# Routing by chunks and halves, and another order of steps in the eight-bit feed-forward network

### Which function is being tuned?

```python
# layer 0 (16 experts, top 4); layer 3 is alike with 8 experts, top 2 and a guard of 1e-6 in the sum
xf = layernorm(x)
probs = softmax(xf @ gate_w.T)
top_w, top_idx = top_k(probs, TOP_K)
top_w = top_w / sum(top_w)
combine = zeros.at[rows, top_idx].set(top_w)      # one row of weights per token
...
# layer 2, the eight-bit network (128 -> 512 -> 128)
def act_quant_fake(x):
    scale = 127.0 / clip(max(abs(x), axis=-1), 1e-05)
    return clip(round(x * scale), -128, 127) / scale
h = layernorm(layernorm(x), ln1_g, ln1_b)
h = act_quant_fake(h) @ ternary(w1).T + b1
h = gelu(h)
h = layernorm(h, ln2_g, ln2_b)
h = act_quant_fake(h) @ ternary(w2).T + b2
x = x + h
```

### Which lines change?

In `route` the normalisation runs in four chunks of eight tiles on VectorE and GpSimd: the statistics of chunk c+1 are gathered before chunk c is applied, and GpSimd computes 1/sqrt for eight tiles at a time. TensorE and ScalarE still go by batches of two tiles, and the normalised tile still has two buffers of a batch each. The gate runs each step on two halves of sixteen tiles, one after the other, where it ran on all 32. In the eight-bit network the wide tile's maximum and what hangs on it are last in VectorE's body; the narrow tile's maximum, its scale and its rounding, and the output of the batch before, come ahead of them; GpSimd computes the narrow tile's 1/sqrt ahead of the wide tile's shift; ScalarE and TensorE take the narrow tile of batch n+2 (integers, transposes, first matmul) ahead of the wide tile of batch n. A wait on `low_b` in `bias` guards the hidden tile's buffer.

```diff
+    CHUNK, HALF = N // 4, N // 2
+        sb, _ = scratch(nc, ctx)
+        stats, mv = sb("r_stats", [P, N, 6]), sb("r_mv", [P, N, 2])
+        veps, rstd, minus_half = sb("r_veps", [P, N]), sb("r_rstd", [P, N]), sb("r_half", [P, CHUNK])
...
-            return column.unsqueeze(2).to_broadcast([P, N, E])
+            return column.unsqueeze(2).to_broadcast([P, HALF, E])
...
-            def gather(m, p):
-                for t in range(NT):
-                    dve.bn_stats(g.stats[p][:, t, :], tile_of(cfg.source, m, t)[:, 0, :]).then_inc(s.stats0, 1)
-                wait_apart(dve, s.stats0, NT * (m + 1))
-                for t in range(NT):
-                    dve.bn_aggr(g.mv[p][:, t, :], g.stats[p][:, t, :]).then_inc(s.mean0, 1)
-
-            def apply(m, p):
-                dve.wait_ge(s.rstd0, m + 1)
-                if not isinstance(m, int) or m > 1:
-                    dve.wait_ge(s.xt_full, m - 1)
-                for t in range(NT):
-                    dve.tensor_scalar(g.xn[p][:, t, :], tile_of(cfg.source, m, t)[:, 0, :], g.mv[p][:, t, 0:1],
-                                      g.rstd[p][:, t:t + 1], ALU.subtract, ALU.mult).then_inc(s.norm0, 1)
-
-            def prologue():
-                gather(0, 0)
-                gather(1, 1)
-                apply(0, 0)
-
-            def body(n, p):
-                if has(n, 1):
-                    apply(n + 1, 1 - p)
-                if has(n, 2):
-                    gather(n + 2, p)
-
-            per_batch(dve, prologue, body)
-
-            e, probs, w, c = gb.e[:, :, 0:E], gb.probs[:, :, 0:E], gb.w[:, :, 0:E], gb.c[:, :, 0:E]
-            dve.wait_ge(s.logits_ready, B)
-            dve.tensor_reduce(gb.nmax[:, :], e, AX_X, ALU.max, negate=True).then_inc(s.maxed, 1)
-            dve.wait_ge(s.maxed, 1)
-            dve.tensor_tensor(out=e, in0=e, in1=wide(gb.nmax[:, :]), op=ALU.add).then_inc(s.shifted, 1)
-            dve.wait_ge(s.exped, 1)
-            dve.tensor_reduce(gb.sum[:, :], e, AX_X, ALU.add).then_inc(s.summed, 1)
-            dve.wait_ge(s.summed, 1)
-            dve.reciprocal(gb.rsum[:, :], gb.sum[:, :]).then_inc(s.rsum, 1)
+            def gather(c):
+                for t in range(CHUNK * c, CHUNK * (c + 1)):
+                    dve.bn_stats(stats[:, t, :], cfg.source[:, t, :]).then_inc(s.stats0, 1)
+                dve.wait_ge(s.stats0, CHUNK * (c + 1))
+                for t in range(CHUNK * c, CHUNK * (c + 1)):
+                    dve.bn_aggr(mv[:, t, :], stats[:, t, :]).then_inc(s.mean0, 1)
+
+            def apply(c):
+                dve.wait_ge(s.rstd0, c + 1)
+                for t in range(CHUNK * c, CHUNK * (c + 1)):
+                    m = t // NT
+                    if t % NT == 0 and m > 1:
+                        dve.wait_ge(s.xt_full, m - 1)
+                    dve.tensor_scalar(g.xn[m % 2][:, t % NT, :], cfg.source[:, t, :], mv[:, t, 0:1], rstd[:, t:t + 1],
+                                      ALU.subtract, ALU.mult).then_inc(s.norm0, 1)
+
+            gather(0)
+            for c in range(1, N // CHUNK):
+                gather(c)
+                apply(c - 1)
+            apply(N // CHUNK - 1)
+
+            def half(x, h, n=None):
+                rows = x[:, HALF * h:HALF * (h + 1)]
+                return rows if n is None else x[:, HALF * h:HALF * (h + 1), 0:n]
+
...
+            for h in range(2):
+                dve.wait_ge(s.logits_ready, B // 2 * (h + 1))
+                dve.tensor_reduce(half(gb.nmax, h), half(gb.e, h, E), AX_X, ALU.max, negate=True).then_inc(s.maxed, 1)
+            for h in range(2):
+                dve.wait_ge(s.maxed, h + 1)
+                dve.tensor_tensor(out=half(gb.e, h, E), in0=half(gb.e, h, E), in1=wide(half(gb.nmax, h)), op=ALU.add
+                                  ).then_inc(s.shifted, 1)
+            for h in range(2):
+                dve.wait_ge(s.exped, h + 1)
+                dve.tensor_reduce(half(gb.sum, h), half(gb.e, h, E), AX_X, ALU.add).then_inc(s.summed, 1)
...
+            for h in range(2):
+                dve.wait_ge(s.split_c, h + 1)
+                dve.tensor_tensor(out=part[h][2], in0=half(rest, h), in1=part[h][1], op=ALU.subtract
+                                  ).then_inc(s.split_d, 1)
...
-            def rstd(m, p):
-                wait_apart(pool, s.mean0, NT * (m + 1))
-                pool.tensor_scalar(g.veps[p][:, :], g.mv[p][:, :, 1], EPS, None, ALU.add).then_inc(s.veps0, 1)
-                pool.wait_ge(s.veps0, m + 1)
-                pool.tensor_tensor(out=g.rstd[p][:, :], in0=g.veps[p][:, :], in1=g.minus_half[:, :],
-                                   op=ALU.pow).then_inc(s.rstd0, 1)
-
-            per_batch(pool, lambda: (rstd(0, 0), rstd(1, 1)), lambda n, p: has(n, 2) and rstd(n + 2, p))
+            pool.memset(minus_half[:, :], -0.5).then_inc(s.halves, 1)
+            pool.wait_ge(s.halves, 1)
+            for c in range(N // CHUNK):
+                at = slice(CHUNK * c, CHUNK * (c + 1))
+                pool.wait_ge(s.mean0, CHUNK * (c + 1))
+                pool.tensor_scalar(veps[:, at], mv[:, at, 1], EPS, None, ALU.add).then_inc(s.veps0, 1)
+                pool.wait_ge(s.veps0, c + 1)
+                pool.tensor_tensor(out=rstd[:, at], in0=veps[:, at], in1=minus_half[:, :], op=ALU.pow
+                                   ).then_inc(s.rstd0, 1)
...
-            act.wait_ge(s.shifted, 1)
-            act.activation(gb.e[:, :, 0:E], gb.e[:, :, 0:E], ACT.Exp).then_inc(s.exped, 1)
+            for h in range(2):
+                e = gb.e[:, HALF * h:HALF * (h + 1), 0:E]
+                act.wait_ge(s.shifted, h + 1)
+                act.activation(e, e, ACT.Exp).then_inc(s.exped, 1)
...
-                pe.wait_ge(s.split_d, 1)
                 for t in range(N):
+                    if t % HALF == 0:
+                        pe.wait_ge(s.split_d, t // HALF + 1)
                     mm = pe.transpose(PT[t // 8][0:3 * E, :].bitcast(BF16)[:, (t % 8) * P:(t % 8 + 1) * P],
...
@@ -2612,6 +2642,8 @@
                                       ALU.mult, ALU.add).then_inc(s.rounded_a, 1)
 
             def bias(m, p):
+                if has(m, -2):
+                    dve.wait_ge(s.low_b, m - 1)
                 for t in range(NT):
                     dve.wait_ge(s.hidden_full, NT * m + t + 1)
                     last = dve.scalar_tensor_tensor(out=hid[p][:, t, :], in0=HB[2 * p + t][:, :],
@@ -2658,20 +2690,23 @@
                 peak_h, guard_h, reciprocal_h, level_h = quantise_steps(dve, qb, g.quant_b, hid[p], p, n)
                 peak_x, guard_x, reciprocal_x, level_x = quantise_x(n + 2, p) if nxx else [lambda: None] * 4
                 gather_hidden(n, p)
+                centre_hidden(n, p)
                 gather_x()
-                centre_hidden(n, p)
                 centre_x()
                 if has(n, 1):
                     bias(n + 1, 1 - p)
                 scale_x()
+                peak_x()
+                guard_x()
                 if has(n, -1):
                     final(n - 1, 1 - p)
-                peak_x()
-                dve.wait_ge(s.shift_h, NT * (n + 1))
-                for step in (peak_h, guard_x, guard_h, reciprocal_x, reciprocal_h, level_x, level_h):
-                    step()
+                reciprocal_x()
+                level_x()
                 if nxx:
                     round_x(n + 2, p)
+                dve.wait_ge(s.shift_h, NT * (n + 1))
+                for step in (peak_h, guard_h, reciprocal_h, level_h):
+                    step()
 
             per_batch(dve, prologue, body, lambda: final(B - 1, 1))
 
@@ -2683,12 +2718,12 @@
                 pool.wait_ge(s.veps_h, n + 1)
                 pool.tensor_tensor(out=g.rstdh[:, :], in0=g.veps[2][:, :], in1=g.minus_half[:, :],
                                    op=ALU.pow).then_inc(s.rstd_h, 1)
+                if has(n, 2):
+                    ln_pool(pool, s, g, 0, n + 2, twice=True)
                 for t in range(NT):
                     pool.wait_ge(s.scaled_h, NT * n + t + 1)
                     pool.tensor_tensor(out=hid[p][:, t, :], in0=hid[p][:, t, :], in1=cfg.shift2,
                                        op=ALU.add).then_inc(s.shift_h, 1)
-                if has(n, 2):
-                    ln_pool(pool, s, g, 0, n + 2, twice=True)
                 wait_apart(pool, s.level_b, n + 1)
                 for t in range(NT):
                     pool.tensor_scalar(hid[p][:, t, :], hid[p][:, t, :], g.quant_b.scale[:, t:t + 1], ROUND,
@@ -2730,15 +2765,14 @@
                 scale_hidden(n, p)
                 if has(n, 1):
                     gelu(n + 1, 1 - p)
+                if has(n, 2):
+                    integers_x(n + 2, p)
+                    transposed_x(n + 2)
                 act.wait_ge(s.rounded_b, NT * (n + 1))
                 act.activation(ints_b, hid[p], ACT.Identity, bias=g.minus_round[:, :]).then_inc(s.low_b, 1)
-                if has(n, 2):
-                    integers_x(n + 2, p)
```

(102 more changed lines are left out.)

### Where does the old version spend its time?

One profiled execution on the slowest core, in us unless ns is written; L12 is line 12 of the kernel. 1 busy time (PEld: TensorE's weight loads), 2 busy tenths in 40 slices (PEclk: granted clock), 3 DMA queues, 4 the chain that ended last, 5 costly groups with the idle time before them and its releaser, 6 DMA issues. The chain is left out here.

```text
span 2678.8 us, 52921 instructions
## 1 busy us (share of the span) xinstructions
PE 1985.1 (74%) x17188; PEld 1295.8 (48%) x17188; DVE 1675.2 (63%) x4320; ACT 941.4 (35%) x1961; POOL 1006.0 (38%) x1781
## 2 busy tenths in 40 slices
PE   3898867739998677777857898887776122699856
PEld 1555544436665344444446566676443011476632
DVE  2666657654445465566523799736676666588659
ACT  0343423222221344444434344440132333455421
POOL 3343421020000377777754344462210455344310
PEclk9999978859998799999979799998788555699959
DMA  4000000000000010001000000000000000000000
GB/s 125 2 0 0 1 1 1 0 0 1 0 0 28 2 27 18 18 18 26 19 18 0 12 0 0 1 0 32 1 0 0 0 0 0 1 1 0 1 4 28
DMA packets 23690, 25.94 MB, mean 10 GB/s; under 512 B 4704, under 2 KB 19488, under 8 KB 23456
## 3 DMA queue, kind: packets, MB, share of 16 engines
q1 hardware_dynamic: 23584, 24.58, 3.6%
HBM read 13.04 MB, written 2.10 MB: 6 GB/s over the span
## 5 line engine op out<-in xcount | busy, mean ns | idle before, releaser
L987 DVE TENSOR_REDUCE negmax<-bank 128x2 f32<-128x512 f32 x256 | 164.5, 685 | 99.3 <-PE bank L1214 99.0
L1923 POOL TENSOR_TENSOR E<-E,recips 128x512 f32<-128x512 f32 x128 | 134.0, 1047 | 234.7 <-DVE recips L1882 234.5
L1075 POOL TENSOR_TENSOR prob<-prob 128x256 f32<-128x256 f32 x256 | 180.0, 735 | 0.0
L1135 ACT ACTIVATE prob<-bank 128x512 f32<-128x512 f32 x256 | 132.2, 602 | 120.8 <-PE bank L1237 120.8
L385 POOL TENSOR_SCALAR_AFFINE_SELECT prob<-prob 128x256 f32<-128x256 f32 x256 | 99.9, 409 | 198.1 <-ACT prob L426 198.1
L306 DVE TENSOR_REDUCE negmax<-bank 128x2 f32<-128x512 f32 (+1 forms) x192 | 122.9, 683 | 69.5 <-PE bank L487 69.5
L2066 PE MATMUL bank<-KX,xT 128*128 128x512 f32 x256 | 144.9, 651 | 20.5 <-ACT KX L1977 15.6
L160 POOL TENSOR_SCALAR veps<-mv 128x2 f32<-128x2 f32 x160 | 35.6, 222 | 322.2 <-DVE mv L191 319.8
L426 ACT ACTIVATE prob<-bank 128x384 f32<-128x384 f32 x256 | 106.3, 495 | 125.2 <-PE bank L513 125.2
L1069 POOL TENSOR_SCALAR_AFFINE_SELECT prob<-prob 128x256 f32<-128x256 f32 x256 | 99.3, 414 | 132.9 <-ACT prob L1135 128.8
L162 POOL TENSOR_TENSOR rstd<-veps,minus_half 128x2 f32<-128x2 f32 x192 | 137.3, 715 | 16.0
(11 more groups left out here) (345 smaller groups left out, 5287.9 us busy)
## 6 DMA issues: line engine op xcount, KB each, us to landing
shared<-recips SPq DMA_DIRECT2D x64, 128.0 KB, 3.2
out_x<-X SPq DMA_DIRECT2D x16, 128.0 KB, 1.8
row_tile<-in_rows SPq DMA_DIRECT2D x1, 1792.0 KB, 14.0
weights_first<-in_L_w SPq DMA_DIRECT2D x3, 512.0 KB, 5.8
sums<-Oraw SPq DMA_DIRECT2D x64, 16.0 KB, 1.7
ctxT<-in_ctxT SPq DMA_DIRECT2D x2, 256.0 KB, 9.8
weights_first<-in_L_w SPq DMA_DIRECT2D x2, 256.0 KB, 4.7
weights_second<-in_L_w SPq DMA_DIRECT2D x2, 256.0 KB, 2.8
```

What stands on the lines that cost most here:

```text
L987: dve.tensor_reduce(negmax[:, qt, :].rearrange("p (g j) -> p g j", g=G)[:, g0:g0 + 2, 2 * jp + odd], two_groups(bank), AX_X, ALU.max, nega ...
L1075: pool.tensor_tensor(out=exps[:, 0:T], in0=exps[:, 0:T], in1=exps[:, T:2 * T], op=ALU.add).then_inc(s.summed, 1)
L1135: act.activation(prob[h % (2 * HG)][:, 0:512], SC[h % HG][:, :], ACT.Exp, scale=cfg.scale).then_inc(s.exp_done, 1)
L1923: pool.tensor_tensor(out=by_head(E[u]), in0=by_head(E[u]), in1=recips[u][:, :].unsqueeze(2).to_broadcast([P, HU, TC]), op=ALU.mult).then_i ...
```

### How long did it take before?

| what | value |
|---|---|
| time, median of 3 | 2680.64 us (2678.05 to 2682.7) |
| the profiled execution's own time | 2680.8 us |
| its span in the trace | 2678.8 us |
| busy in the span: PE, DVE, ACT, POOL | 1985.1, 1675.2, 941.4, 1006.0 us |
| first routing: first gather at | 539.93 us |
| first routing: the gate's first step (maximum of the logits) at | 583.55 us |
| first routing: the gate's last step (rest of the split) at | 599.48 us, 0.69 us long |
| eight-bit network: one batch, wide maximum to wide maximum | 13.29 us |

### Did it help?

Change in run time: -1.6%.

The changed kernel takes 2631.58 us (median; 2628.65 to 2634.15) where the kernel before takes 2679.35 us in the same comparison: a ratio of 0.984, 95% interval 0.982 to 0.986, 47.8 us less: a gain of 1.6%, clear of the noise. The profiled execution's span is 2629.1 us (2678.8 us before).

The account below looks back on a forecast made before the run. Latency and order, where one in-order engine waits for another's short answer, were taken to bound the kernel, not throughput. Two routings at 22 us and the eight-bit network at 32 us sum to 54 us less: 2626 us, range 2606 to 2648.

Parts of the forecast that it names:

- The routing's term: Routing: VectorE's wait for rstd goes, normalisation some 34 us in place of 43.6, gate's halves about 1 us; two routings 22 us.
- TensorE's pace: Routing: the next limit, transposes and logits of a batch within about 1.4 to 1.5 us, 24 us for 16 batches.
- The two gathers of eight tiles ahead: Routing: two gathers of eight tiles stand ahead of TensorE's 16 batches, about 6 us.
- a tail and an allowance for stalls: Routing: a tail of about 2.8 us behind TensorE's batches, and 1 us for stalls, the normalised tile having only two buffers.
- The network's term: Eight-bit network: period from 13.29 us to 11.0, so 2.3 us less in some 14 periods, 32 us.
- VectorE's order, not the loop through GpSimd: Eight-bit network: the shift is finished 10.42 us into a 13.29 us period, so 2.87 us go to order on VectorE.
- VectorE's own work: Eight-bit network: VectorE waits 3.5 us in a period, so its own work is about 9.8 us.
- The feared case: Eight-bit network: work moved ahead delays the wide maximum, period grows to 15 us, its 27 us give about 2686 us.

### Why was the prediction right, and both of its terms were not?

The prediction said 2626 us (2606 to 2648), 54 us less; measured 2631.58 us, 47.8 us less. The direction holds, and so does what each part was to remove: VectorE's waits. That the sum came within 6 us of the measured time is luck. It was put together from 22 us of the two routings and 32 us of the eight-bit network, and each of these was mis-sized by 15 us or more, in opposite directions: with the changed routing alone the kernel took 2640.1 us against 2677.87 us, so routing gave 37.8 us, and the network gave 12.4 us in the traces (193.6 to 181.2 us over its 15 periods). The two errors nearly cancel.

**The main cause of the outcome: VectorE's wait for rstd in the routing is gone.** It is the larger part of the gain: the changed routing alone gave 37.8 us of the 47.8 us. Before, a batch's statistics were followed at once by the step that needs 1/sqrt of them (rstd) from GpSimd, and VectorE idled 1.2 to 1.4 us in a period of 2.7 us. Now the gathering of other tiles' statistics stands between. From the first gather to the last maximum of the logits the first routing took 43.6 us before and takes 26.2 us. With chunks of two tiles in place of eight, but a gather still ahead of each use, it took 24.0 us and the kernel 2626.42 us: the order gives it, not the chunk's size. The gate's halves gave 1.8 us in the first routing (16.6 to 14.8 us).

**The routing's term was too small.** The step that failed was TensorE's pace: a batch's transposes and logits, which follow one another within 1.4 us, were taken as a period of 1.4 to 1.5 us. Where VectorE now waits for TensorE, a batch takes 1.2 us: the next batch's transposes start before the logits' duration is over (557.95 against 557.20 + 0.91 = 558.11 us), so the time from the first to the last of one batch is not a period. Over 16 batches that is some 5 of the nearly 8 us by which the term of each routing fell short. The two gathers of eight tiles ahead were put at 6 us and measured 4.5 us (538.00 to 542.46). With the smaller terms, a tail and an allowance for stalls, the normalisation came out at 26.2 us in place of 34. TensorE's granted clock was as low as before in this stage (0.52 and 0.50 on average, 0.5 being 1.2 GHz, the lower of the two levels 1.2 and 2.4 GHz), so the clock is not the reason.

**The network's term was too large.** The prediction took 2.3 us from each period: 13.3 down to 11.0 us. It saw rightly that VectorE's order, not the loop through GpSimd, cost the 2.9 us ahead of the wide tile's maximum, and that VectorE's own work would be the bound. It failed in taking that work, 9.8 us per period, to keep its durations in another order: VectorE's busy time rose from 9.3 to 11.7 us per period. The new order puts the narrow tile's scale-and-shift (times rstd, plus a row of offsets) beside the instruction with which GpSimd adds such a row to the wide tile: the step takes 2.18 us instead of 0.61, and VectorE, now busy for 94% of the time (70% before), passes that on. The wide tile's centring grew too, from 1.38 to 1.72 us on average; no run takes that apart. The period fell to 12.41 us and not to 11.0. With the narrow tile's row read from PSUM instead of SBUF and all else equal the step took 0.60 us beside the same GpSimd shift, the period was 11.38 us and the kernel 2617.96 us, ratio 0.9775 to the kernel before. The 0.4 us that are left to 11.0 are less than the next collision costs: in that run a 128x2 step, the lower bound on the narrow tile's maximum, took 0.85 us instead of 0.17 and ended with GpSimd's shift. What the period would be without it, no run shows.

The Trainium skill states the rule on its page "SBUF — State Buffer", section "Who interferes with whom": a VectorE instruction with two inputs in SBUF contends with a GpSimd instruction that reads SBUF, through a read interface that they share. The runs agree: 2.18 us with both tensors in SBUF, 0.60 us with one in PSUM. In the changed kernel the slowed pair ended at 2124.46, 0.15 us after GpSimd's shift (2124.31). The bias, one of whose tensors lies in PSUM, keeps 1.41 us although GpSimd's shift starts beside it. In the run with the row in PSUM the narrow tile's maximum, with one input, kept its 0.42 us beside the shift.

**The feared case did not come.** The prediction named as its strongest way to end slower that work moved ahead of the wide tile's maximum would delay it behind TensorE and GpSimd, to a period of 15 us. The period is 12.41 us, and GpSimd's 1/sqrt for the narrow tile, now ahead of its shift of the wide tile, did not hold up the wide maximum: the shift is done 2.35 us before the maximum starts.

### What carries over to other kernels?

A request to another engine and the use of its answer should have other work of the waiting engine between them; here the work of one batch of two tiles was enough, and larger chunks added nothing. A new order also changes what runs side by side: before counting on old durations, look for VectorE instructions with two SBUF tensors that come to lie beside a long GpSimd instruction. For the pace of a pipelined engine take the distance of starts where it is already the bound, not the time that one piece of work takes from its first start to its last end.

### What did the runs show of the hardware?

- An instruction of 128x2 elements went from 0.17 to 0.85 us beside GpSimd's shift, in the run with the row in PSUM. It ended 0.02 us after that shift. It has one tensor as input, so two inputs are not the only way to be held up. The same section of the Trainium skill says that such an operation (a tensor with scalars) can use both port pairs in its fast mode; whether this instance was in that mode, no run here shows.
- GpSimd's 1/sqrt took 1.66 us for 128x8 elements and 0.71 us for 128x2, so four times the columns cost 2.3 times the time. In the changed routing no wait of VectorE for these 1.66 us is shown.
- GpSimd is slowed as well: its 128x2 `tensor_scalar` ahead of the 1/sqrt of the wide tile (line 2717) took 0.54 us beside VectorE's centring, where it took 0.23 us before, ahead of that centring (line 2682).
- With chunks of two tiles the kernel's ratio was 0.9804, with chunks of eight 0.9839, and the intervals touch, so a difference of the whole is not shown. In the traces the normalisation is 2.2 us shorter: a chunk of eight is gathered twice for 4.5 us before the first use, a chunk of two for 1.9 us (536.27 to 538.19).
